# The scratch phase between projection and attention taken into both: clock, position and gate factors made one chunk ahead beside attention

## The edit

The second phase is gone. In the first phase the clock's projection is a matmul of its own with its bias as a third matmul; it shares the softplus of the gate (tiles of 1088 in place of 1024 columns), is turned and stored with 16 copies of each row. Positions and gates are stored to memory as well, each with a DMA a chunk, and VectorE takes the positions' maximum chunk by chunk. v goes straight to its place among the ones.

In the attention a unit (half of the heads, one chunk: query, key, position, gate, clock) comes with one load. The units of chunk 0 are worked out at the start; those of chunk c + 1 in pieces after the diagonals of the four groups of chunk c. ScalarE makes the exponential, VectorE the sum, the inverse and the product, GpSimd the factors and the high and low parts, and GpSimd's queue issues the six stores and the next unit's load. SyncE's queue loads keys (8 buffers in place of 5) and queries, waits for a chunk's stores ahead of groups 0 and 2, and stores a group's sums with one DMA; the MLP phase loads them by chunk.

The first phase:

```diff
+    BACK = TPC + 1
     with ExitStack() as ctx:
         def sb(name, shape, dt=F32):
             return ctx.enter_context(nc.sbuf_tensor(name, shape, dt))
...
+                sp.wait_ge(s_wr, USES * c + 2 + KT)
+                sp.dma_start(pt_dram[bass.ds(c, 1)].rearrange("a p m n -> p (a m) n"), px[:, :, :]).then_inc(s_ptout, 16)
...
+                dve.wait_ge(s_rt, BACK * c)
+                step(v.tensor_scalar(gd[:, :], ga[:, :], 1.0, -1.0, ALU.add, ALU.add))
+                step(v.tensor_tensor(gd[:, :], ga[:, :], gd[:, :], ALU.subtract))
+                step(v.tensor_tensor(gd[:, :], gd[:, :], gl[:, :], ALU.add))
+                v.scalar_tensor_tensor(out=gd[:, :], in0=gx[:, :], scalar=0.0, in1=gd[:, :],
+                                       op0=ALU.max, op1=ALU.add).then_inc(s_softclk, 1)
+                dve.wait_ge(s_softclk, c + 1)
                 dve.wait_ge(s_gexp, c)
                 for m in range(KT):
-                    st.step(v.tensor_tensor_scan(gsum[:, m, :], ones[:, :], gd[:, m, :], carry[:, m:m + 1],
+                    st.step(v.tensor_tensor_scan(gsum[:, m, :], ones[:, :], gd[:, m * CH:(m + 1) * CH], carry[:, m:m + 1],
...
+                dve.wait_ge(s_wr, USES * c + 2 + KT)
+                v.tensor_reduce(keep["pmax"][:, :, bass.ds(c, 1)].rearrange("p m a -> p (m a)"), px[:, :, :], AX.X,
+                                ALU.max).then_inc(s_pmax, 1)
...
+            def store(c):
+                pool.wait_ge(s_gexp, c + 1)
+                pool.dma_start(gt_dram[bass.ds(c, 1)].rearrange("a p m n -> p (a m) n"), gex[:, :, :]).then_inc(s_gtout, 16)
+                pool.wait_ge(s_qkt, BACK * (c + 1))
+                pool.dma_start(clk_dram[bass.ds(c, 1)].rearrange("a h d n -> h (a d) n"),
+                               clkt[:, :].rearrange("h (a n) -> h a n", a=1).to_broadcast([H, DH, CH])).then_inc(s_clkout, 16)
...
+                act.wait_ge(s_clkout, 16 * c)
+                act.wait_ge(s_rt, BACK * (c + 1))
+                s.activation(clkt[:, :], ps_xt[0:H, 0, :], ACT.Copy).then_inc(s_qkt, 1)
+                act.wait_ge(s_qkt, BACK * c + TPC)
                 act.dma_start(qkt_dram[bass.ds(c, 1)].rearrange("a p m n -> p (a m) n"), qkt[:, :, :]).then_inc(s_qktout, 16)
...
+                act.wait_ge(s_gtout, 16 * c)
+                s.activation(gex[:, :, :], gsum[:, :, :], ACT.Exp).then_inc(s_gexp, 1)
             def body(c, before, after):
+                act.wait_ge(s_softclk, c)
+                for use in range(2):
+                    act.wait_ge(s_w, USES * c + use + 1)
+                    lo = KT * CH + use * 2 * H
+                    s.activation(gx[:, lo:lo + 2 * H], ps_w[:, use, 0:2 * H], ACT.Copy).then_inc(s_wr, 1)
+                act.wait_ge(s_pmax, c)
+                act.wait_ge(s_ptout, 16 * c)
                 for m in range(KT):
-                    act.wait_ge(s_w, USES * c + m + 1)
...
+                    s.activation(px[:, m, :], ps_w[:, use % 2, :], ACT.Identity,
...
+                    s.activation(gx[:, m * CH:(m + 1) * CH], ps_w[:, use % 2, :], ACT.Identity,
+                                 bias=gpb[:, m:m + 1]).then_inc(s_wr, 1)
+                act.wait_ge(s_wr, USES * c + 2 + 2 * KT)
+                s.activation(ga[:, :], gx[:, :], ACT.Abs).then_inc(s_abs, 1)
...
+                    s.activation(keep["vx"][:, bass.ds(c * TPC + t, 1), :, 0:DH].rearrange("p a h d -> p (a h) d"),
+                                 ps_w[:, use % 2, 0:D].rearrange("p (h d) -> p h d", d=DH), ACT.Copy).then_inc(s_wr, 1)
...
+                pe.wait_ge(s_softclk, c + 1)
...
+                pe.wait_ge(s_qkt, BACK * c + TPC - 1)
+                for t in range(TPC):
+                    lo = KT * CH + t * H
+                    ins = m_.transpose(ps_xt[0:H, 0, t * P:(t + 1) * P], gd[:, lo:lo + H], keep["ident"][:, :])
+                ins.then_inc(s_rt, 1)
...
+                for use in range(2):
+                    out = bank(c, use)
+                    for t in range(2):
+                        tok = slice((2 * use + t) * P, (2 * use + t + 1) * P)
+                        for k in range(KT):
+                            m_.matmul(out[:, t * H:(t + 1) * H], xnt[:, k, tok], wc[:, k, :], start=(k == 0), stop=False)
+                        ins = m_.matmul(out[:, t * H:(t + 1) * H], ones[0:1, 0:P], clockb[0:1, :], start=False, stop=True)
+                    ins.then_inc(s_w, 1)
...
@@ -462,294 +532,8 @@
             turn_back(NCH - 1)
...
```

The attention and the MLP phase:

```diff
-    SRING, KRING, ERING, LAG = 3, 5, 4, 2
+    SRING, KRING, ERING, ORING, LAG = 3, 8, 4, 3, 2
...
+    HIGH = ((0, 1), (0, 2))
+    LOW = (2, 1)
...
+            def store_sums(n):
                 c, g = GROUPS[n]
                 sp.wait_ge(s_out, n + 1)
...
+                sp.dma_start(sums[c, g], out[n % ORING][:, :]).then_inc(s_att[n % ORING], 16)
+            for m in range(KT):
+                sp.dma_start(unit[m][:, :, :], units[m, 0]).then_inc(s_first[m], 16)
+            sp.dma_start(causal[:, :], a["causal"]).then_inc(s_const, 16)
+            for n, (c, g) in enumerate(GROUPS):
+                if g % 2 == 0:
+                    sp.wait_ge(s_rows[g // 2], 16 * STORES * (c + 1))
+                if n >= 2:
+                    sp.wait_ge(s_st, PAIRS * (ends[n - 2] + 1))
+                load(qs[n % 2], 0, g, c, s_q[n % 2])
...
+                        load(ks[s % KRING], 1, g, k, s_k[s % KRING])
+                if n >= ORING:
+                    store_sums(n - ORING)
+            for n in range(len(GROUPS) - ORING, len(GROUPS)):
+                store_sums(n)
...
+            def numerator(c, m):
+                u = KT * c + m
+                pool.wait_ge(s_div, u + 1)
+                g_.tensor_tensor(unit[m][:, GATE, :], unit[m][:, GATE, :], ge8[m][:, :], ALU.mult).then_inc(s_num, 1)
+            def factors(c, m):
+                u = KT * c + m
+                pool.wait_ge(s_rec, u + 1)
+                pool.wait_ge(s_num, u + 1)
+                if u:
+                    pool.wait_ge(s_full, u)
+                g_.tensor_tensor(fac[:, 0, :], unit[m][:, GATE, :], rec[m][:, :], ALU.mult).then_inc(s_rge, 1)
+                pool.wait_ge(s_rge, 2 * u + 1)
+                g_.tensor_tensor(rec[m][:, :], rec[m][:, :], pcs8[m][:, :], ALU.mult).then_inc(s_rge, 1)
+                pool.wait_ge(s_rge, 2 * u + 2)
+                g_.tensor_tensor(fac[:, 1, :], rec[m][:, :], pexp[m][:, :], ALU.mult).then_inc(s_fac, 1)
+            def parts(c, m):
+                u = KT * c + m
+                pool.wait_ge(s_full, u + 1)
+                if u:
+                    before = u - 1
+                    pool.wait_ge(s_rows[before % KT], 16 * STORES * (before // KT + 1))
+                g_.tensor_copy(high[:, :, :], full[:, :, :]).then_inc(s_high, 1)
+                pool.wait_ge(s_high, u + 1)
+                for w in range(2):
+                    for r in HIGH[w]:
+                        pool.dma_start(rows_out[w, r, m, c], high[:, w, :].bitcast(F32)).then_inc(s_rows[m], 16)
+                g_.tensor_tensor(low[:, :, :], full[:, :, :], high[:, :, :].bitcast(F32), ALU.subtract).then_inc(s_low, 1)
+                pool.wait_ge(s_low, u + 1)
+                for w in range(2):
+                    pool.dma_start(rows_out[w, LOW[w], m, c], low[:, w, :].bitcast(F32)).then_inc(s_rows[m], 16)
+                if c + 1 < NCH:
+                    pool.dma_start(unit[m][:, :, :], units[m, c + 1]).then_inc(s_in[m], 16)
+            for m in range(KT):
+                numerator(0, m)
+                factors(0, m)
+                parts(0, m)
+            for c, g in GROUPS:
+                if c + 1 < NCH:
+                    if g == 0:
+                        numerator(c + 1, 0)
+                        factors(c + 1, 0)
+                    if g == 1:
+                        parts(c + 1, 0)
+                        numerator(c + 1, 1)
+                    if g == 2:
+                        factors(c + 1, 1)
+                    if g == 3:
+                        parts(c + 1, 1)
+            for m in range(KT):
+                pool.wait_ge(s_rows[m], 16 * STORES * NCH)
         @block.scalar
         def _(act):
             s = nc.scalar
+            def positions(c, m):
+                u = KT * c + m
+                taken(act, c, m)
+                if c:
+                    act.wait_ge(s_fac, u - KT + 1)
+                s.activation(pexp[m][:, :], unit[m][:, POS, :], ACT.Exp, bias=npmax[:, m:m + 1]).then_inc(s_pe, 1)
+            act.wait_ge(s_setup, 3)
+            for m in range(KT):
+                positions(0, m)
             for step in range(len(STEPS)):
+                n, s_, j = STEPS[step]
+                c, g = GROUPS[n]
                 off = offset(step)
                 if step >= ERING:
@@ -887,11 +780,13 @@
                 for p in range(PAIRS):
                     u = PAIRS * step + p
                     if on_diagonal(step):
```

(191 more changed lines are left out.)

365 lines of the change are left out of this document (64 added, 301 removed).

## What the kernel has to compute

```python
xn = _layernorm(x, ln1_g, ln1_b)
q = _rope(_l2norm((xn @ Wq).reshape(Bx, Tx, H, Dh)), times)
k = _rope(_l2norm((xn @ Wk).reshape(Bx, Tx, H, Dh)), times)
v = (xn @ Wv).reshape(Bx, Tx, H, Dh)
clock = jax.nn.softplus(xn @ clock_w + clock_b).reshape(Bx, Tx, H, 1)
gj = -jax.nn.softplus(xn @ gate_w + gate_b).reshape(Bx, Tx, H, Dh)
gcp = jnp.exp(jnp.clip(jnp.cumsum(gj, axis=1), -60.0, 50.0))
q = q * gcp
k = k / (gcp + 1e-08)
p = (xn @ p_w + p_b).reshape(Bx, Tx, H, Dh)
p_max = jnp.max(p, axis=1, keepdims=True)
p_exp = jnp.exp(p - p_max) * clock
p_cs = jnp.cumsum(p_exp, axis=1)
q = q / (p_cs + 1e-08)
k = k * p_exp
scores = jnp.einsum('bqhd,bkhd->bhqk', q, k) / math.sqrt(Dh)
scores = jnp.where(jnp.tril(jnp.ones((Tx, Tx), dtype=bool)), scores, -jnp.inf)
out = jnp.einsum('bhqk,bkhd->bqhd', jax.nn.softmax(scores, axis=-1), v).reshape(Bx, Tx, D)
x1 = out @ out_w + out_b + residual
```

## The kernel as it stood

| what | value |
|---|---|
| median of 3 runs | 2541.86 us (2540.58 to 2544.78) |
| the profiled execution's own time | 2541.74 us |
| its span in the trace | 2539.9 us, mean granted TensorE clock 0.897 |
| busy: PE, ACT, DVE, POOL | 2033.5, 1494.1, 1149.5, 765.8 us |
| DMA: read, written | 147.23 MB, 46.14 MB |
| first score matmul of the attention | 531.0 us |
| last score matmul, last exponential start | 1558.1, 1559.2 us |

### One profiled run, no edit

The page is one execution under the profiler, slowest core; times in us unless marked ns, Lnnn a source line. Parts: engine busy times, 40 slices in busy tenths (PEclk is TensorE's granted clock), DMA queues, the critical chain, the costliest instruction groups (busy, mean ns, idle before and its releaser), DMA issues. The chain is left out here.

```text
span 2539.9 us, 37120 instructions
## 1 busy us (share of the span) xinstructions
PE 2033.5 (80%) x11670; PEld 1085.6 (43%) x11671; DVE 1149.5 (45%) x2180; ACT 1494.1 (59%) x1911; POOL 765.8 (30%) x574
## 2 busy tenths in 40 slices
PE   5666310049999999999999997899976999999970
PEld 3334200013323233222223222566654888888860
DVE  5888777756422222121111110366654555555553
ACT  2555411138999999999999995233322444444430
POOL 2444266620000000000000000234323777777764
PEclk9888755559999999999999998999996999999985
DMA  3111145544333222222222222011102222222223
GB/s 72 66 66 58 42 132 169 181 107 105 88 88 80 67 73 71 67 65 73 65 65 65 65 63 66 25 42 42 42 25 74 90 90 93 93 93 87 93 64 124
DMA packets 120413, 199.05 MB, mean 78 GB/s; under 512 B 22257, under 2 KB 46065, under 8 KB 120306
## 3 DMA queue, kind: packets, MB, share of 16 engines
q1 hardware_dynamic: 109554, 176.64, 24.7%
q10 hardware_dynamic: 8448, 12.58, 1.3%
q0 software_dynamic: 2304, 8.39, 1.0%
HBM read 147.23 MB, written 46.14 MB: 76 GB/s over the span
## 5 line engine op out<-in xcount | busy, mean ns | idle before, releaser
L893 ACT ACTIVATE ex<-ps_s 128x1024 f32<-128x1024 f32 (+3 forms) x1152 | 984.5, 1130 | 64.0 <-DVE ps_s L956 55.4
L926 PE MATMUL ps_o<-ex,vx 128*32 128x512 f32 (+3 forms) x4608 | 580.8, 577 | 0.4 <-ACT ex L893 0.4
L909 PE MATMUL ps_s<-qs,ks 48*128 48x512 f32 (+3 forms) x2304 | 500.8, 478 | 64.8 <-DMA ks<-rows_scratch 40.0
L909 PEld LDWEIGHTS ps_s<-qs,ks 48*128 48x128 f32 x2304 | 214.5, 186 | 627.4 <-ACT ex L893 455.4
L956 DVE TENSOR_TENSOR ps_s<-ps_s,causal 128x256 f32<-128x256 f32 x256 | 102.4, 430 | 730.9 <-PE ps_s L909 730.9
L1154 POOL DMA_DIRECT2D xc<-in_x x1 | 0.9, 948 | 1031.6 <-POOLq L794 1031.6
L1711 DVE SCALAR_TENSOR_TENSOR y<-ps_yy,comb,y 128x256 f32 x480 | 199.2, 477 | 149.1 <-issue 145.8
L1643 POOL TENSOR_TENSOR wl<-raw,wh 128x768 fp32r<-128x768 f32 x122 | 226.3, 1855 | 24.5 <-ACT wh L1618 24.5
L1649 POOL TENSOR_TENSOR hlo<-hh,hhi 128x512 fp32r<-128x512 f32 x120 | 156.0, 1300 | 148.2 <-ACT hhi L1629 148.2
L1625 ACT ACTIVATE sg<-ps_g 128x512 f32<-128x512 f32 x120 | 71.9, 599 | 186.7 <-PE ps_u L1663 186.7
L663 PE MATMUL ps_ct<-ident,stage 128*128 128x128 f32 x64 | 17.8, 434 | 177.0 <-POOL stage L626 177.0
(11 more groups left out here) (195 smaller groups left out, 3059.5 us busy)
## 6 DMA issues: line engine op xcount, KB each, us to landing
ks<-rows_scratch SPq DMA_DIRECT2D x288, 192.0 KB, 3.3
raw<-in_experts_w SPq DMA_DIRECT2D x122, 384.0 KB, 2.9
rows_scratch<-high SPq DMA_DIRECT2D x64, 256.0 KB
qs<-rows_scratch SPq DMA_DIRECT2D x64, 192.0 KB, 4.0
qkt_scratch<-qkt ACTq DMA_DIRECT2D x8, 1024.0 KB, 4.2
qk_in<-qkt_scratch SPq DMA_DIRECT2D x16, 512.0 KB, 4.1
rows_scratch<-low SPq DMA_DIRECT2D x32, 256.0 KB
xin<-in_x SPq DMA_DIRECT2D x8, 512.0 KB, 4.4
```

Of the source, the lines that this page charges most:

```text
L893: s.activation(ex[step % ERING][:, 2 * p:2 * p + 2, off:], ps_s[u % SRING][:, :, off:], ACT.Exp, scale=DH ** -0.5 / QSCALE).then_inc(s_ex, 1)
L909: ins = t_.matmul(ps_s[u % SRING][:, i, off:], ks[s % KRING][lo:lo + SROWS, p, j * P:(j + 1) * P], qs[n % 2][lo:lo + SROWS, p, off:], star ...
L926: ins = t_.matmul(ps_o[n % 2][h * VW:(h + 1) * VW, off:], vx[:, kb, head, :], ex[step % ERING][:, h, off:], start=opens(step), stop=closes ...
```

## Expected

It took the second phase's 16 DVE and GpSimd units to bound the time before the first score, then ScalarE's exponentials the attention. Removing 186 us and giving back 42 leaves 144 us gained: 2398 us, range 2362 to 2440.

## On the chip

New time over old: 0.9655, so faster.

The kernel after takes 2453.84 us (median of 4 runs, 2451.5 to 2459.3) against 2541.74 us (4 runs beside it): ratio 0.9655, 95% interval 0.9637 to 0.9674. It is 88 us faster; the forecast was 144 us, to 2398 us, and the time lies above its range of 2362 to 2440.

What follows compares the result with a forecast made beforehand.

Steps and rivals of the forecast that it cites:

- what is taken off the path: Between projection and first score: one unpipelined unit, some 41 us, stays in place of 227, which removes 186 us.
- The unit's load: In the one unit left ahead of the first score: its load was put at 7 us.
- The six issues on GpSimd: In the unit ahead of the first score: six issues at 0.95 us each, 6 us in all.
- its factors: In the unit ahead of the first score: three factors on GpSimd, two near 2.0 us, 5.4 us in all.
- The load of queries and keys at the end: Last term before the first score: loading queries and keys was put at 4 us.
- what the attention gives back: Attention: 18 us of waiting around chunk 0, 5 us of delayed masks, 10 us of ScalarE's position exponentials; 33 us.
- 18 forecast: Early attention: chunk 0's groups are short while two units take GpSimd some 20 us each, 18 us of waiting.
- 5 forecast: Attention, chunk 1: the extra DVE work delays masks, 5 us.
- ScalarE's extra exponentials: Attention: ScalarE does 14 position exponentials of 0.7 us inside its bound, 10 us.
- the first phase, forecast 8 us more: Projection phase: clock's matmuls and turns, wider gate tiles and VectorE's maximum, partly repaid by a shorter ScalarE wait; 8 us more.
- taken off a wait: First phase: ScalarE waits for the softplus only, not the clipped sum, a 51.2 us wait, repaying part of the new work.
- 1 forecast: Start of the MLP phase: it begins by loading sums, 1 us more.

## Review

### Why the prediction was right about the attention and wrong by 54 us about the first phase

**The main cause of the measured time.** The separate phase of 16 units between projection and attention fell from 227.5 us to 45.2 us (from the block's first load to the first score matmul), and that is the gain: 182 us. The attention gave 36 us back and the projection phase 62 us, and the rest of the kernel took 5 us less. That leaves 89 us between the two traces, and 88 between the medians (2541.74 to 2453.84).

**Right: what is taken off the path.** I had forecast 41 us for the one unit that stays ahead of the first score, in place of 227, so 186 us. It took 45.2. That the sum came so near is in part luck, since single terms were off and made up for each other. The unit's load took until 374.1 us for its first user, 8.6 us after its issue, not 7. The six issues on GpSimd took 0.6 us each, not 0.95; its factors took 1.26 us each with no other work beside them, where I had counted two of them at 2.0. The load of queries and keys at the end was the term furthest off: 9.1 us from its first issue (401.6 us) to the first score matmul, not 4.

**Right in sum: what the attention gives back, 36 us against 33.** The shares were wrong and made up for each other. From the first exponential to the last diagonal one of chunk 1's first group it takes 68.4 us against 47.7 (20.6 more, 18 forecast); from there to the same place of chunk 2, 66.6 against 52.8 (13.8 more, 5 forecast); all that follows 927.6 against 925.1 (2.5 more, where 10 were forecast for ScalarE's extra exponentials). In the second of these stretches the masks on the diagonals, which are VectorE's work, come behind its own sums and inverses: the idle time of ScalarE ahead of the large exponentials, ended by a mask, rose from 36.9 to 74.5 us over the attention.

**Wrong: the first phase, forecast 8 us more, measured 62.** I had added up the new work and taken off a wait: ScalarE's gate copies used to wait 51.2 us for the clipped sum and would now wait for the earlier softplus only. The step that failed is that one. The wait was harmless before, since TensorE had the gates' matmuls done while it stood. The change put two waits for VectorE ahead of the copies that free the two banks TensorE writes to in turn, one for the softplus at the clock's copies and one for the maximum at the positions' copies, and so TensorE could no longer work ahead. The chunk went from 32.67 to 38.69 us, 42 us over seven periods. That these two waits cost much only together is shown by five runs: with the maximum moved to where VectorE is idle the kernel took 2449.77 us, 4 us less than the change; with the clock moved behind the gates 2487.53, 34 more; with both moves 2433.97; with the clock copied at once to a tile of its own, so that its copies wait for no softplus, 2460.75, 7 more; and with that tile and the maximum moved 2427.44, at 35.10 us a chunk. So 25 of the 42 us are the two waits in series (seven times 38.69 less 35.10).

What the other 17 us are is worked out from rows, not shown. By VectorE's time in that last run, 10 us are added work (1.22 us of maximum and 0.22 us of wider gate tiles a chunk) and 7 us longer idle time ahead of the sum of squares. This is no list of causes: in six of the seven chunks VectorE waits another 1.8 us or more right behind the maximum, so a kernel without the maximum would mostly wait longer there. What VectorE waits for is the chain of TensorE and ScalarE that starts with the clock's projection. No run took the clock's projection away.

**Wrong: the start and the end of the first phase, not in the sum at all.** The first chunk is 14.0 us longer up to its qkr, VectorE's sum that completes the rotated queries and keys. 6.2 us are four instructions of the norm that GpSimd's memsets hold up: with the memsets moved the first qkr came 6.2 us earlier and the kernel took 2448.94 us, 5 less. The maximum ahead of the first qkr is worth 1.4 us: with it moved, the qkr came at 75.8 us in place of 77.2. Another 6.2 us lie between the turned-in x (the normalised input, transposed) and the first position copy (11.4 us against 5.2), with the clock's matmuls between them. With the clock moved behind the gates these 11.4 us fell to 5.3, but the first qkr came only 2.9 us earlier, as the clock's copies then stand ahead of the softplus. After the last qkr 6.1 us more pass to the next block's load. The last stores of gates and clock are issued by GpSimd at 349.69 and 355.99 us, the clock's stores take 8.5 us (median) to land, and the next load is issued at 365.53; this was read, not tried.

**The end.** The start of the MLP phase after the last exponential came 1.2 us later (1 forecast), where its sums now have to be loaded. The rest of the kernel, which the change leaves alone, took 6 us less, most of it in the experts' loop (518.7 to 514.0 us between its first and last sum). Why stays open.

### What to carry to other kernels

Before a wait is counted as gained, ask what the other engines have already done while it stands: a wait whose operands are ready costs only itself, one that holds a bank stops the engine that fills it. Where TensorE has two banks to write to in turn, look for copies that wait for another engine's previous round and so hold a bank. Here the best kernel was the one in which the copy out of the bank goes at once to a small tile of its own, and only the copy out of that tile waits; moving the clock's copies to the end instead cost 34 us while the other wait stood. When one wait is taken away and little is gained, look for the second behind it before the theory is dropped: here one alone gave 4 us, and 33 once the other was gone.

### What the runs showed of the hardware

GpSimd's work can hold up a VectorE instruction for as long as it lasts: while two memsets ran for 6.96 us, one fp32 tensor_scalar of 128x256 took 7.02 us, and four of them took 1.38 us once the memsets were elsewhere. The Trainium skill, page "SBUF — State Buffer", section "Who interferes with whom", says that the two engines share a pair of ports that is locked for a whole instruction, and that tensor_scalar can be in a mode that needs it; the trace agrees, 7.02 us against the memsets' 6.96.

The attention of the kernel after has a similar case, between VectorE's product of two tiles and GpSimd's subtraction for the low part:

```profile
442.62 3.84 DVE L866 TENSOR_TENSOR unit_in<-ge,pcs 128x512 f32<-128x512 f32 x1
```

```profile
440.91 2.62 POOL L732 DMA_DIRECT2D rows_scratch<-high  x4 [0.30 <-POOL high L728]
443.55 2.35 POOL L733 TENSOR_TENSOR low<-full,high 128x1024 fp32r<-128x1024 f32 x1
```

The product takes 3.84 us here and ends at 446.46 us, 0.56 after the subtraction, though its own record begins first, while GpSimd still issues stores. The same product takes 0.69 us where GpSimd begins an instruction 0.05 us after it (at 377.86, 422.39 and 488.23 us); there GpSimd's own product takes 1.76 to 1.80 us in place of the 1.27 to 1.29 at 396.44 and 448.31. What the longer product costs the attention was not tried.

TensorE ran most of the clock's small matmuls at the lower of its two clock levels (0.5 is 1.2 GHz, 1.0 is 2.4 GHz). In one chunk of the kernel after, the granted clock was 1.00 from 221 to 222 us, as they began, 0.50 from 224 to 226, as they ended, still 0.50 from 229 to 231, when the positions' matmuls began after a wait of 3.15 us, and 1.00 again from 233. Four of the clock's matmul records took 0.61 us at the start of this and 1.03 at its end. In the chunk before, a weight load of the positions' or gates' matmuls took 0.34 us up to 194.97 us and 0.19 from 195.57, and one began 0.85 us after the last at first and 0.43 us later on. What this costs the first phase was not tried.
